# A second tile of each period is fetched row by row by ScalarE

### What is the reference?

```python
h = jnp.maximum(_layernorm(x, axis=-1), 0.0)
...
coeff = w_comp[etype]
h_src = h[src]
msg_b = jnp.einsum('ei,bio->ebo', h_src, weight)
msg = jnp.einsum('ebo,eb->eo', msg_b, coeff)
msg = msg * edge_norm[:, None]
agg = jax.ops.segment_sum(msg, dst, num_segments=N)
return jax.nn.relu(agg + bias)
```

### Which lines change?

Of each period's 128 tiles the last but one is no longer gathered by GpSimd. ScalarE fetches its 128 rows with a transfer each into a new buffer `rows_by_act`: five at the end of each group, behind the copy of the indices, so that 26 of the 32 groups have some. It loads the row numbers into registers once every four groups. TensorE waits for these rows in the last group of the period. To free a semaphore, the loads of the last matrix tiles, which are used behind the loop, are counted in pairs.

```diff
         SINGLE = (STEPS_A - 1, U - 1, TPG - 1)
+        BY_ACT = TPG - 2
+        ACT_ROWS = 5
...
-                          ).then_inc(last_loaded[c], 16)
+                          ).then_inc(last_loaded[c // 2], 16)
...
-                    gather_group(0, idx_ready, it, u, SINGLE[2] if (r, u) == SINGLE[0:2] else TPG)
+                    gather_group(0, idx_ready, it, u, BY_ACT if (r, u) == SINGLE[0:2] else TPG)
...
+            act.wait_ge(src_single_in, 32)
+            act.wait_ge(table_stored, 32)
+            act_rows = [act.alloc_register(f"act_row{n}") for n in range(ACT_ROWS * U // 2)]
+
+            def rows_at(r, u):
+
+                first = min(P, (r * U + u) * ACT_ROWS)
+                return first, min(P, first + ACT_ROWS)
+
+            def load_act_indices(t, r, u):
+
+                first, last = rows_at(r, u)[0], rows_at(r, u + U // 2 - 1)[1]
+                if first == last:
+                    return
+                act.load(act_rows[0:last - first], src_by_act[0:1, bass.ds(t * P + first, last - first)])
+
+            def load_act_rows(r, u):
+
+                for n in range(*rows_at(r, u)):
+                    row = act.snap(act_rows[n - rows_at(r, u - u % (U // 2))[0]], min_val=0, max_val=N - 1)
+                    act.dma_start(rows_by_act[n:n + 1, :], tables[0][bass.ds(row, 1), :]).then_inc(by_act_in, 16)
+
             def step(it, t, r):
                 for u in range(U):
+                    if u % (U // 2) == 0 and not isinstance(t, int):
+                        load_act_indices(t, r, u)
...
                     copy_idx(it(ST, ST + u * TPG), u, idx_ready)
+                    if not isinstance(t, int):
+                        load_act_rows(r, u)
...
                     pe.wait_ge(singles_in, t * (16 * P) + 16 * P)
+                    pe.sem_inc(pe_waited, 1)
+                    pe.wait_ge(by_act_in, t * (16 * P) + 16 * P)
...
-                    tile, arrived = last_tiles[q - PAIRS], last_loaded[q - PAIRS]
+                    tile, arrived = last_tiles[q - PAIRS], last_loaded[(q - PAIRS) // 2]
```

More of the change, by code:

```diff
@@ L184, in gnn_kernel @@
         rows_single = sb("rows_single", [P, D], f32)
+        rows_by_act = sb("rows_by_act", [P, D], f32)
         rows = sb("rows", [P, U, TPG, D], f32)
@@ L216, in gnn_kernel @@
         sums_a = arena_coef[0:H3W, 0:NBLK * P]
-        src_single = arena_coef[H3W + 15:H3W + 16, 0:PERIODS * P].bitcast(i32)
+        src_single, src_by_act = (arena_coef[H3W + 15:H3W + 16, n * PERIODS * P:(n + 1) * PERIODS * P].bitcast(i32)
+                                  for n in range(2))
         sums_st = acc[:, 1, 0:NBUF * 512].rearrange("p (n c) -> p n c", n=NBUF)
@@ L340, in gnn_kernel @@
         singles_in = sem("singles_in")
+        by_act_in = sem("by_act_in")
         gathered = [sem(f"gathered{u}") for u in range(U)]
@@ L381, in gnn_kernel @@
         spare_loaded = [sem(f"spare_loaded{n}") for n in range(SPARE)]
-        last_loaded = [sem(f"last_loaded{n}") for n in range(FULLC)]
+        last_loaded = [sem(f"last_loaded{n}") for n in range(FULLC // 2)]
         tile_mm = sem("tile_mm")
@@ L562, in _ @@
                          ).then_inc(src_single_in, 16)
-            sp.wait_ge(src_single_in, 16)
+            sp.dma_start(src_by_act.rearrange("o (t e) -> o t e", e=P),
+                         src[0:PERIODS * P * SUB].rearrange("(o t n e) -> o t n e", o=1, n=P, e=SUB)[:, :, P - 2, :]
+                         ).then_inc(src_single_in, 16)
+            sp.wait_ge(src_single_in, 32)
             sp.wait_ge(table_stored, 32)
@@ L1663, in products @@
                 for t in range(TPG):
-                    gathered_rows = rows_single[:, :] if single and t == SINGLE[2] else rows[:, u, t, :]
+                    gathered_rows = rows[:, u, t, :]
+                    if single and t >= BY_ACT:
+                        gathered_rows = (rows_by_act if t == BY_ACT else rows_single)[:, :]
                     if k:
@@ L1740, in multiply_last @@
                 n = tiles_before(PERIODS) + q
-                once = q >= PAIRS or spare_place(q) is not None
-                multiply_tile(PERIODS, q, 16 if once else ring_loads(q), n if q else n + 1, LAST_BANKS[q % 2])
+                once = spare_place(q) is not None
+                multiply_tile(PERIODS, q, 32 if q >= PAIRS else 16 if once else ring_loads(q), n if q else n + 1, LAST_BANKS[q % 2])
             def rows_in(it, k, u, t, r):
@@ L1748, in rows_in @@
                     return it(tile_inc, tile_inc * (STEPS * k + 1) - (16 * PAD_TILES[u] if k or isinstance(t, int) else 0))
-                period = STEPS_A * tile_inc - 16
+                period = STEPS_A * tile_inc - 32
                 if k:
@@ L1753, in rows_in @@
                     return PERIODS * period + tile_inc - 16 * PAD_TILES[u]
-                return t * period + (tile_inc * (r + 1) - (16 if r == SINGLE[0] else 0))
+                return t * period + (tile_inc * (r + 1) - (32 if r == SINGLE[0] else 0))
             def wait_rows(it, k, u, t, r):
```

### What did one profiled run look like?

How to read it: one execution, slowest core, us unless ns; L and a number is a source line. 1 busy time by engine, 2 the same in 40 slices (tenths; PEclk the granted TensorE clock), 3 DMA queues, 4 the chain that set the end, 5 groups by cost and what they waited for, 6 DMA issues and landing times.

```text
span 2255.1 us, 60457 instructions
## 1 busy us (share of the span) xinstructions
PE 1485.2 (66%) x11820; PEld 837.0 (37%) x11821; DVE 1852.6 (82%) x7347; ACT 967.0 (43%) x3125; POOL 1507.0 (67%) x1582
## 2 busy tenths in 40 slices
PE   1277665665666656666666656656667667677999
PEld 1133333333333333333333333333333334335765
DVE  7599998988988988988988989979989989985400
ACT  4155454544444444444444445445444444441100
POOL 2777777777777777777777777777777777760000
PEclk7556666766856866866757768768868868878899
DMA  5233332323333334334334325325335435458394
GB/s 180 68 72 79 68 72 62 82 55 69 85 65 79 75 70 89 75 72 97 74 67 103 89 61 108 86 62 125 84 67 123 95 79 111 92 118 200 132 333 150
DMA packets 433108, 218.36 MB, mean 97 GB/s; under 512 B 323851, under 2 KB 381631, under 8 KB 432275
## 3 DMA queue, kind: packets, MB, share of 16 engines
q1 hardware_dynamic: 227695, 120.23, 18.9%
q0 software_dynamic: 49968, 51.73, 12.6%
q10 hardware_dynamic: 154884, 40.14, 8.8%
HBM read 166.40 MB, written 46.30 MB: 94 GB/s over the span
## 4 chain that ended last, share of the span: by engine, by line
POOL 48%; issue 19%; PE 13%; DVE 6%; DMA 6%; SPq 4%; ACT 1%; POOLq 1%; DVEq 1%; ACTq 0%
POOL rows L725 48%; PE ps L1843 6%; DMA rows<-table,idx 5%; PE ps L1652 2%; PE ps L1670 2%; DVE arena_win L1306 2%; DVE arena_win L1294 2%; SPq L579 1%; PE ps L1852 1%; SPq L588 1%; PE ps L1725 1%; PE ps L1873 1%; ACT arena_win L925 1%; POOLq L723 1%; SPq L571 0%
## 5 line engine op out<-in xcount | busy, mean ns | idle before, releaser
L725 POOL DMA_INDIRECT rows<-table,idx x1551 | 1490.0, 961 | 511.7 <-issue 450.1
L1294 DVE TENSOR_SCALAR arena_win<-ps,keys 128x128 bf16<-128x128 f32 x2352 | 796.9, 339 | 124.6 <-PE ps L1652 120.4
L1652 PE MATMUL ps<-arena_win 128*128 128x392 bf16 x2352 | 723.8, 437 | 203.2 <-DVE arena_win L1306 179.6
L922 ACT ACTIVATE edge_rows_f<-ps 128x392 fp8e4<-128x392 f32 x784 | 388.8, 496 | 1044.1 <-PE ps L1652 1022.4
L1306 DVE TENSOR_SCALAR arena_win<-iota_q,key_rel 128x392 bf16<-128x392 f16 x2352 | 767.5, 326 | 0.0
L1670 PE MATMUL ps<-wts,rows 128*64 128x48 f32 x6224 | 349.0, 269 | 393.3 <-DMA rows<-table,idx 353.2
L1670 PEld LDWEIGHTS ps<-wts,rows 128*64 128x64 f32 x6224 | 299.6, 180 | 594.9 <-issue 503.5
L925 ACT ACTIVATE arena_win<-ps,neg_exact 128x392 bf16<-128x392 f32 x784 | 456.9, 583 | 0.0
L1652 PEld LDWEIGHTS ps<-arena_win 128*128 128x128 bf16 x2352 | 218.3, 116 | 459.2 <-issue 166.3
L1202 DVE TENSOR_TENSOR wts<-hot,ps 128x384 f32<-128x384 f32 x392 | 211.7, 540 | 0.0
L1725 PE MATMUL ps<-node_rows_a,arena_rows 128*97 128x512 fp8e4 x542 | 169.6, 442 | 10.3 <-DVE arena_coef L1331 7.4
(11 more groups left out here) (190 smaller groups left out, 919.1 us busy)
## 6 DMA issues: line engine op xcount, KB each, us to landing
a_dram<-edge_rows_f SPq DMA_DIRECT2D x101, 392.0 KB
node_rows_a<-a_dram ACTq DMA_DIRECT2D x124, 256.0 KB
types<-types_dram SPq DMA_DIRECT2D x200, 128.0 KB
rows<-table,idx POOLq DMA_INDIRECT x1551
rows_single<-table SPq DMA_DIRECT2D x1536, 0.2 KB
keys<-keys_dram SPq DMA_DIRECT2D x784, 3.0 KB
arena_cols<-a_dram SPq DMA_DIRECT2D x4, 3136.0 KB, 10.7
acc<-a_dram SPq DMA_DIRECT2D x4, 3136.0 KB, 14.5
```

The lines of the kernel that those rows point to most:

```text
L725: pool.indirect_dma_start(rows[:, u, t, :], None, tables[k], bass.IndirectOffsetOnAxis(ap=idx[:, u, t:t + 1].bitcast(u32), axis=0),).then_ ...
L922: act.activation(a_half[:, s // HW, :, (s % HW) * WD:(s % HW + 1) * WD], win.rearrange("p (b d) -> p b d", d=WD), ACT.Copy, saturate=True)
L1294: dve.tensor_scalar(row_hot[:, j, v, :], iota_l, keys[:, 2 * u + j, v, 1:2], None, ALU.is_equal)
L1652: ins = pe.matmul(ps[:, 3 + j, 0:WCOL], row_hot[:, j, v, :], col_hot[:, j, v, :], start=v == 0, stop=v == WVIS - 1)
```

### How fast was the old version?

| what | before |
|---|---|
| time, median of 3 runs | 2255.7 us (2252.98 to 2255.97) |
| the profiled execution: its own time | 2256.9 us |
| the profiled execution: span of the trace | 2255.1 us |
| VectorE busy | 1852.6 us (82%) |
| GpSimd busy | 1507.0 us (67%) |
| TensorE busy with matmuls | 1485.2 us (66%) |
| ScalarE busy | 967.0 us (43%) |
| chain that ended last, largest shares | GpSimd 48%, issue 19%, TensorE 13% |

### What happened to the run time?

New time over old: 0.9943, so faster.

| | before | after |
|---|---|---|
| time, median of 5 runs each | 2254.76 us | 2241.94 us |
| lowest and highest | 2252.71 to 2255.97 us | 2239.90 to 2243.41 us |
| ratio, 95% interval | | 0.9943 (0.9929 to 0.9958) |
| span of the profiled execution | 2255.1 us | 2240.1 us |
| last gather of GpSimd ends at | 2021.91 us | 2003.63 us |

The kernel became 12.8 us faster by the medians, and 15.0 us between the two traces.

What follows compares the result with a forecast made beforehand. GpSimd was taken to bound the kernel: 12 gathers fewer x 1.26 = 15 us, less 2 to 3 us of side costs, left 12 to 13 us and so 2243 us, with 8 chances in 10 for 2237 to 2263 us.

Steps and rivals of the forecast that it cites:

- The main cause: In the loop, GpSimd is full and sets the end; 12 gathers fewer, at 1.26 us each, save 15 us.
- the 15 us of the sum: On GpSimd's path, 12 gathers taken away x 1.26 us each, before anything is taken off.
- the 12 to 13 us forecast: Whole kernel: the gain left of 15 us once 2 to 3 us are taken off.
- the 2243 us forecast: Whole kernel: predicted time, with 8 chances in 10 for 2237 to 2263 us.
- The 2 to 3 us taken off: Gain lost to ScalarE's register loads every four groups, collisions with its other work, and coarser semaphores at the loop's end.
- The step that missed: On ScalarE, five fetches delay the following window copy by 0.3 to 1 us, which is then made up; GpSimd stays slowest.
- the next gap: ScalarE's idle time behind the following window copy, 1.80 us, said to take up that copy's delay.
- 4.6 us a group: ScalarE's load per 5.04 us group: about 0.47 x 5.04 + 0.38 + 1.83; full, but not the slowest.
- The price of the issues: On ScalarE at a group's end, five row fetches take about 1.83 us, judged by SyncE's three in 1.10 us.
- The rival: ScalarE's copies pace TensorE's windows and VectorE; 312 groups lose 0.1 us each, 31 against 15 gained, near 2272 us; slower: 0.22.

### Why was the prediction right, with one step that missed?

**The main cause: 12 gathers of GpSimd.** The prediction said that GpSimd is full through the loop and that 12 gathers of 1.26 us, 15 us in all, lie on the path that sets the end. That held (the row itself gives 1.27 us, the median from one gather to the next is 1.25: 15 us by either). With the 12 gathers given back and all else as changed, the kernel took 2257.3 us, 1.0001 of the time before (0.9991 to 1.0010); with the fetches left out and the gathers not given back, it took 2243.7 us, 0.9943, the ratio of the change itself. Within these intervals the gathers alone make the whole difference. The change's interval, 0.9929 to 0.9958, is 9.5 to 16 us, so the 15 us of the sum and the 12 to 13 us forecast both lie within it; that the median came out 1.1 us from the 2243 us forecast is finer than these runs resolve, and so in part luck.

**The 2 to 3 us taken off.** They were put down to ScalarE's register loads, to collisions with its other work, and to the semaphores that now count loads in pairs. The size fits (15.1 less 12.8 is 2.3 us), the reasons are not shown. Without any fetch or register load the kernel was not faster. The pairs cost nothing there: from the first of the last matrix tiles to the start of the last two, TensorE needed 9.16 us before (2052.32 to 2061.48) and 9.16 us after (2037.25 to 2046.41). What a trace does show is 3.3 us given back behind the last gather, 236.5 us to the end in place of 233.2: the loop runs behind its gathers there, and behind the last gather the chain of waits goes through VectorE and not through a gather. Without the fetches these 3.3 us were gone, but in that trace GpSimd's gathers ended 4.8 us later. With the fetches kept and the gathers given back the stretch was 235.9 us, though there the chain enters it through the landing of a gather. SyncE's load of the row numbers ahead of the loop is small too: the first gather began at 48.05 us, 47.83 before. So the net cost of the fetches is not told apart from zero.

**The step that missed: the copy comes late by 0.3 to 1 us and the next gap takes that up, since ScalarE with its 4.6 us a group is full but not the slowest.** The price of the issues held: five take 1.85 us in the median, 1.83 were forecast. The rest did not. The next gap vanished: with five rows and a tile load issued, one window copy follows another without idle time, TensorE's waits for ScalarE's copies rose from 19.3 to 296.3 us, and from the end of a group's last gather to the index copy behind its products it was 11 to 13 us in the mean of the first half of a period, where it had come down to 5.5 us within eight groups. In the groups that have both rows and a tile load, the case that the 4.6 us were added up for, the loop took 5.21 us in the mean (periods 5 to 12), above the 5.0 of GpSimd's four gathers. In the eleventh period the distance thus grew from 11.8 to 15.5 us over 20 groups. What the estimate left out: the load of 20 row numbers, 1.57 us (median) every four groups, or 0.4 us a group; the other 0.2 us stay open. The groups with rows and no tile load took 4.57 us, those with neither 4.39: these gave the lag back, not the next gap, and eight groups of row buffers, some 40 us, held it meanwhile. With every row fetched twice the kernel took 2654 us, so the room left on ScalarE is small.

**The rival.** It said that ScalarE's copies would pace TensorE's windows, and that each of the 312 groups with rows would lose 0.1 us, so that the kernel ended near 2272 us. The first half came true: 182 of TensorE's 183 waits for a window copy lie in groups with rows. The price did not: it presupposes that the losses add up, and they are given back in most periods, where the loop with ScalarE's work takes less over 32 groups than GpSimd's gathers. In the last two of the twelve periods, which have the most tile loads, they are not, and the stretch behind the last gather was 3.3 us longer. ScalarE's fetches, tried with the gathers given back, moved the time by 0.01% (between -0.09% and 0.10%).

**The reading of the chain.** After the change the chain of waits gives GpSimd 22% in place of 48%, and ScalarE 23%. Read alone it says that ScalarE is the new limit. It isn't: a chain passes through whichever engine is late at that moment, and the two take turns within a period. GpSimd's own row decides: 507.1 us of idle time over 1,539 gathers, 454.5 of it the 0.3 us behind each, as before. The Trainium skill, "Perfetto Trace Analysis", section "Optimization Strategy", says that a kernel can have several regimes, with the most-contended engine changing over time. The traces agree, with regimes as short as half a period of 160 us. The same page, section "DMA Optimizations", says that balancing transfers over the engines that can issue them may help where the making of descriptors is the limit. Here one tile of 128 moved off GpSimd brought 0.57%. More of it on the same engine has a price: 1,536 further issues on ScalarE, with no more gathers taken off, cost 412 us.

### What carries over to other kernels?

Where an engine shows no idle time but its fixed gap, as GpSimd here, work taken off it was worth its full price within the noise, and the engine that takes it over may fall behind locally, as long as the buffers between the two hold the lag and its mean over the cycle stays below: compare means over a cycle, and the lag with the depth of the buffers, and look for the cycles with the most other work, here the last two. Don't take the largest share of the chain of waits for the limit; look whether the suspected limit ever idles, and put the moved work back with all else kept. The issues of small transfers don't count as busy: a ScalarE that reads 42% busy was nearly full, as 1,536 more issues cost 0.27 us each.

### What did the runs show of the hardware?

A transfer of one row at an address from a register takes ScalarE's sequencer 0.40 us from one to the next (median in the changed kernel; five take 1.85 us), of which the profile counts 0.23 us as the issue. It holds up ScalarE's next instructions though its engine is idle: the copy waited 3.2 us behind ten of them. Loading 20 row numbers from SBUF to registers took 1.46 to 2.57 us, 1.57 us in the median, as much as four rows' issues; loading 8 took 0.75 us. A gather of 128 rows costs GpSimd 0.944 us and 0.30 us to the next, with and without ScalarE's transfers: the median is 0.944 us in all five traces.
